# An audio tower on one core: the second attention's operand is split token by token and transposed by DMA instead of by TensorE

## The chip, the cores and the metric

The kernel is written for Trainium2 and runs on one core of one chip. The metric is the device time of one launch in microseconds (us). A profile is one execution, recorded by the hardware; its span runs from the first to the last instruction of the core.

## What is computed

32 audio clips of 40,000 samples go through a feature front and two transformer layers. Every clip is cut into 250 frames (tokens); a Fourier transform, mel filters, a logarithm and a projection make 192 channels per token. Then come four residual blocks, each on the layer norm of the running sum. The one this document is about is the second attention:

```python
def _L1_attn_ref(x, Wk, Wq, Wv):          # x: layernorm(h), one clip is 250 tokens x 192
    mean = jnp.mean(x, axis=(-2, -1), keepdims=True)
    var = jnp.mean(jnp.square(x - mean), axis=(-2, -1), keepdims=True)
    xn = (x - mean) * jax.lax.rsqrt(var + EPS)
    keys = jnp.einsum('bcd,od->bco', xn, Wk)
    queries = jnp.einsum('bcd,od->bco', xn, Wq)
    values = jnp.einsum('bcd,od->bco', xn, Wv)
    att = jax.nn.softmax(jnp.einsum('bid,bjd->bij', queries, keys), axis=-1)
    return jnp.einsum('bjd,bij->bid', values, att)
...
h = h + _L0_attn_ref(_layernorm(h, axis=-1), ...)     # stage B: first attention
h = h + _L0_ffn_ref(_layernorm(h, axis=-1), ...)      # stages C, X: 8 experts, best 2 per token
h = h + _L1_attn_ref(_layernorm(h, axis=-1), ...)     # stages N, D
h = h + _L1_ffn_ref(_layernorm(h, axis=-1), ...)      # stages E, O: switch, 8 experts, best one
```

## The kernel before

A clip's 250 tokens are held as two halves of 125 tokens on the partitions ("token-major", `[125, 2, 192]`). The work of one clip is cut into stages, and the program is a loop of 38 steps: in step j, stage A and L work on clip j, B on j-1, C and X on j-2, N on j-3, D on j-4, E on j-5 and O on j-6 (`STAGES`). So a step of the full pipeline does one clip's worth of every stage, for seven different clips. The loop is unrolled, and every engine has its own instruction stream, written out by hand; nothing reorders it. An engine executes its instructions strictly in the written order, and waits on semaphores (`pe_...`, `ac_...`, `ve_...`, `po_...` count what TensorE, ScalarE, VectorE and GpSimd have finished).

Precision comes from pairs of float16: an operand is its float16 rounding ("high") plus the float16 of what is left ("low"). A product takes five matmuls: high x high, high x low, low x high for channels 0 to 127, and two for channels 128 to 191, whose high and low parts share one "mixed" block of 128 rows (low on rows 0 to 63, high on 64 to 127).

The steps that the change touches, for stages N and D:

- ScalarE, stage N, L609: `y2` is the layer norm of `h2` (float32, token-major). It waits for the expert sum of the step before, and for the transposes that last read `y2`.
- TensorE, stage D, at the start of the next step: `split_transposes(bank_d, y2)`, four float32 transposes (L761 twice, L763 twice) into the accumulator bank `bank_d`.
- ScalarE, L547: copies the 128 x 500 result to `xn_s` as float16, high and mixed.
- VectorE, L1036 and L1037 (helper `low_parts`): subtracts to get the low parts. TensorE then waits for `ve_xnt`, and multiplies: L752 (`bank_d<-xn_s,qk_h`, ten matmuls), later the scores (L910) and the values (L745 `bank_d<-wv_h,xn_s`).

Around it, in the order of one step: TensorE transposes the frames of clip j (L808, waits for the frames' DMA), the operand of D, that of B (L771) and that of C (L761, L763, `bank_c`), then does stage O (L836 to L842), A (L847, L864), B (L854), D (L752) and the router of C (L745 `bank_c`). VectorE waits for that router's result at L1140 (`top`), then works through the top-2 choice, `neg_top` (L1142), the mixing weights, the low parts of E (L1036, L1037 `y_s<-bank_e`), the first expert pair (L1069, L1074), `neg_max` (L1198) and the switch's choice (`best` L1206 to `hot` L1219). TensorE waits for `hot` at L948.

GpSimd copies `h2` to `h3` for stage D (L439) once VectorE has written the output tile of stage O (L1126, `ve_out`), and right behind it adds `h0` and `y0` (L447). SyncE issues all DMAs: in a step, the load of the frames (L360), then, when VectorE has written it, the store of the output (L373).

Of the kernel before, what the change touches and what calls it, by code (L numbers as in the profile page):

```python
# [41 lines left out]
ALU = mybir.AluOpType  # L42
ACT = mybir.ActivationFunctionType
F32 = mybir.dt.float32
F16 = mybir.dt.float16
# [41 lines left out]
def tower(nc, x, dft, ident, iota, mel_w, dct_w, embed_w, attn_w, router_w, expert_w, wq, wk, wv,  # L87
# [4 lines left out]
    with ExitStack() as ctx:  # L92
# [98 lines left out]
        xn_s = sb("xn_s", [128, 3, TOKENS], F16)  # L191
# [43 lines left out]
        def halves(bank, rows, n):  # L235
# [9 lines left out]
        s_embed = sem("s_embed")  # L245
        s_frames = [sem(f"s_frames{i}") for i in range(2)]
# [5 lines left out]
        pe_clip, pe_y2t, pe_qk, pe_values, pe_scores_d, pe_probs_t, pe_mix_d = (  # L252
            sem(n) for n in ("pe_clip", "pe_y2t", "pe_qk", "pe_values", "pe_scores_d", "pe_probs_t", "pe_mix_d"))
# [5 lines left out]
        ac_y2, ac_xnt, ac_qk, ac_values, ac_probs_d, ac_probs_t = (  # L259
            sem(n) for n in ("ac_y2", "ac_xnt", "ac_qk", "ac_values", "ac_probs_d", "ac_probs_t"))  # L260
# [7 lines left out]
        ve_clip_var, ve_clip_rvar, ve_xnt, ve_values, ve_max_d, ve_probs_t = (  # L268
            sem(n) for n in ("ve_clip_var", "ve_clip_rvar", "ve_xnt", "ve_values", "ve_max_d", "ve_probs_t"))
# [78 lines left out]
        def _(sp):  # L348
# [3 lines left out]
            def step(j, par, clip):  # L352
                a, e = clip("A"), clip("O")
# [13 lines left out]
                if e is not None:  # L367
# [5 lines left out]
                    sp.dma_start(dst, out_sb[ep][:, :, :]).then_inc(s_stored[ep], 16)  # L373

# [7 lines left out]
        def _(pool):  # L382
# [132 lines left out]
        def _(act):  # L515
# [13 lines left out]
            def step(j, par, clip):  # L529
# [71 lines left out]
                if n is not None:  # L601
# [4 lines left out]
                    if old(n, 1):  # L606
                        act.wait_ge(pe_y2t, n)
# [3 lines left out]
                    last.then_inc(ac_y2, 1)  # L611
                if l is not None:
# [96 lines left out]
        def _(pe):  # L709
# [21 lines left out]
            def passes(act_s, act_g, parts, cols, toks):  # L731
                high, mixed, low = (act_s[:, n, toks] for n in range(3))
                if act_g is None:
                    last_act, kg = mixed, slice(0, 128)
                else:
                    kg = slice(0, KM if parts is w1_h else KG)
                    last_act = act_g[kg, toks]
# [49 lines left out]
            def step(j, par, clip):  # L787
# [590 lines left out]
```

## Time and profile before

| | before |
|---|---|
| time, median of 3 runs (lowest to highest) | 838.09 us (837.82 to 838.5) |
| time of the profiled execution | 837.42 us |
| its span | 835.6 us |
| busy: TensorE matmul, weight load | 769.5 us (92%), 681.8 us (82%) |
| busy: VectorE, ScalarE, GpSimd | 706.6 us (85%), 550.5 us (66%), 317.1 us (38%) |
| TensorE's mean granted clock | 0.981 of full |

PE is TensorE, PEld its weight load, DVE VectorE, ACT ScalarE, POOL GpSimd, SP SyncE. Around the span lie 1.8 us of the profiled execution's time. "Idle before" is time in which an engine stood still ahead of an instruction; "<-" names what ended it. A busy share of TensorE includes overlapped matmuls, so starts of consecutive rows tell more than durations.

### The profile page before, as it was taken

The page shows a single profiled execution, that of the slowest core. Times are in us where ns is not written, and L with a number is a line of the kernel's source. Part 1 is how long each engine was busy: PE and PEld are TensorE (multiplying, and loading weights), DVE is VectorE, ACT ScalarE, POOL GpSimd, SP SyncE. Part 2 cuts the span into 40 slices and gives each one's busy share as a digit, 9 for nine tenths or more (in the row PEclk, how much of TensorE's full clock was granted, in tenths as well). Part 3 has the DMA queues.
Part 4 walks back from the last instruction along what each step waited for, and adds up shares of the span by engine and source line. Part 5 has one row for each costly group of instructions (what it writes and reads, how often), then busy time and mean ns, then how long its engine had stood idle before and what let it go on. Part 6 is the DMA issues. An engine that isn't in the chain of part 4 may idle for free.

```text
span 835.6 us, 19129 instructions
## 1 busy us (share of the span) xinstructions
PE 769.5 (92%) x6420; PEld 681.8 (82%) x6420; DVE 706.6 (85%) x2711; ACT 550.5 (66%) x1316; POOL 317.1 (38%) x663
## 2 busy tenths in 40 slices
PE   5398999999999999999999999999999999999865
PEld 3276888888898888888889888888889888888754
DVE  1278899999999999999999999999999999998651
ACT  4446476776676777676677777676667677656653
POOL 2114244344444334333444344434444443433321
PEclk9999899999999999999999999999999999999995
DMA  3200000000000000000000000000000000000000
GB/s 97 71 7 10 1 1 16 15 16 16 15 14 7 13 15 16 15 16 16 15 16 6 12 15 15 16 16 16 15 16 10 9 13 16 11 10 11 11 14 15
DMA packets 19372, 13.69 MB, mean 16 GB/s; under 512 B 9224, under 2 KB 18816, under 8 KB 19274
## 3 DMA queue, kind: packets, MB, share of 16 engines
q1 hardware_dynamic: 19274, 12.47, 5.7%
q8 instruction: 51, 0.84, 0.4%
q14 instruction: 47, 0.39, 0.1%
HBM read 6.32 MB, written 6.14 MB: 15 GB/s over the span
## 4 chain that ended last, share of the span: by engine, by line
PE 55%; DVE 33%; issue 4%; DMA 3%; ACT 2%; POOL 1%; SPq 0%; DVEq 0%; ACTq 0%; POOLq 0%
PE bank_x L745 15%; PE bank_c L752 9%; DVE h L1069 4%; DMA expert_f<-in_expert_w 3%; PE bank_d L752 3%; DVE h L1074 3%; PE bank_b L854 2%; DVE neg_top L1142 2%; DVE qk_tl L1157 2%; DVE neg_max L1198 2%; PE bank_b L978 2%; PE bank_e L836 2%; PE bank_e L841 2%; PE bank_e L837 2%; DVE y_s L1037 2%
## 5 line engine op out<-in xcount | busy, mean ns | idle before, releaser
L745 PE MATMUL bank_x<-expert_h,y_s 128*125 128x384 f16 x1024 | 213.6, 331 | 3.2 <-DVE h L1074 3.0
L407 POOL TENSOR_SCALAR var_eps<-moments 125x2 f32<-125x2 f32 x128 | 30.3, 237 | 377.1 <-issue 306.4
L745 PEld LDWEIGHTS bank_x<-expert_h,y_s 128*125 128x125 f16 x1024 | 133.3, 138 | 29.7 <-DVE h L1074 8.9
L1069 DVE SCALAR_TENSOR_TENSOR h<-bank_x,mix_w,h 125x192 f32<-125x192 f32 x256 | 93.8, 406 | 3.0 <-PE bank_x L745 1.4
L411 POOL TENSOR_TENSOR rdev<-var_eps,minus_half 125x2 f32<-125x2 f32 x128 | 91.1, 712 | 10.7
L1074 DVE SCALAR_TENSOR_TENSOR h<-bank_x,mix_w,h 125x192 f32<-125x192 f32 x256 | 93.8, 408 | 0.0
L745 PE MATMUL bank_x<-expert_h,y_g 97*125 97x384 f16 x256 | 84.9, 332 | 0.0
L1043 DVE BATCH_NORM_STATS2 stats<-h 125x6 f32<-125x192 f32 x256 | 79.4, 352 | 6.4 <-ACT h L618 2.1
L752 PE MATMUL bank_c<-y_s,w_h 128*128 128x250 f16 x512 | 74.9, 275 | 4.1 <-ACT units_h L653 2.7
L752 PEld LDWEIGHTS bank_c<-y_s,w_h 128*128 128x128 f16 x512 | 50.6, 104 | 13.2 <-ACT units_h L653 3.7
L618 ACT ACTIVATE h<-bank_a 125x384 f32<-125x384 f32 x32 | 15.7, 490 | 61.4 <-PE bank_a L932 61.4
L1056 DVE TENSOR_SCALAR y<-h,moments,rdev 125x192 f32<-125x192 f32 x128 | 51.6, 444 | 3.7 <-POOL rdev L411 2.7
L836 PE MATMUL bank_e<-w_h,units_h 128*125 128x192 f16 x256 | 48.8, 250 | 1.2 <-ACT units_h L671 1.2
L837 PE MATMUL bank_e<-w_l,units_h 128*125 128x192 f16 x256 | 48.5, 249 | 0.0
L1050 DVE BATCH_NORM_AGGREGATE moments<-stats 125x2 f32<-125x6 f32 x256 | 32.0, 166 | 17.2 <-issue 0.4
L478 POOL TENSOR_TENSOR units_l<-units,units_h 128x500 f16<-128x500 f32 x32 | 36.4, 1137 | 22.6 <-ACT units_h L653 22.6
L671 ACT ACTIVATE units<-bank_c 128x500 f32<-128x500 f32 x32 | 18.8, 587 | 37.8 <-PE bank_c L752 37.8
L752 PE MATMUL bank_d<-xn_s,qk_h 128*128 128x250 f16 x320 | 40.2, 272 | 3.4 <-DVE xn_s L1037 3.4
L482 POOL TENSOR_TENSOR units_l<-units,units_h 128x500 f16<-128x500 f32 x32 | 38.6, 1205 | 11.5 <-ACT units_h L671 11.5
L676 ACT ACT_TABLE_LOAD x33 | 42.3, 1283 | 0.6
L627 ACT ACTIVATE probs_d<-bank_d,neg_max 125x250 f32<-125x250 f32 x64 | 29.4, 464 | 19.1 <-DVE neg_max L1198 19.1
L645 ACT ACT_TABLE_LOAD x32 | 41.1, 1283 | 0.6
(220 smaller groups left out, 2285.6 us busy)
## 6 DMA issues: line engine op xcount, KB each, us to landing
out<-out_sb SPq DMA_DIRECT2D x32, 187.5 KB
frame_sb<-in_x SPq DMA_DIRECT2D x32, 97.7 KB
expert_f<-in_expert_w SPq DMA_DIRECT2D x1, 768.0 KB
expert_f<-in_expert_w SPq DMA_DIRECT2D x1, 582.0 KB
w_sb<-in_w SPq DMA_DIRECT2D x1, 384.0 KB
w_f<-in_w SPq DMA_DIRECT2D x1, 256.0 KB
w_f<-in_w SPq DMA_DIRECT2D x1, 210.0 KB
wv_f<-in_wv SPq DMA_DIRECT2D x1, 192.0 KB, 27.8
```

The lines of the kernel that those rows point to most:

```text
L411: pool.tensor_tensor(rdev[k][:, :], var_eps[k][:, :], minus_half[0:T, :], ALU.pow).then_inc(po_rdev[k], 1)
L482: pool.tensor_tensor(units_l[:, 2:4, :], units[:, 2:4, :], units_h[:, 2:4, :], ALU.subtract).then_inc(po_units, 1)
L645: act.preload_act_table(ACT.Gelu)
L676: act.preload_act_table_set("natural_log_exp_and_others")
L745: last = pe.matmul(out_ap, a_, w_, start=(n == 0), stop=(n == len(five) - 1))
L752: last = pe.matmul(out_ap, w_, a_, start=(n == 0), stop=(n == len(five) - 1))
L836: pe.matmul(out_ap, units_h[:, u, half(t)], w2_h[:, u, :], start=(u == 0), stop=False)
L837: pe.matmul(out_ap, units_h[:, u, half(t)], w2_l[:, u, :], start=False, stop=False)
L1043: dve.bn_stats(stats[k][:, t, :], src[:, t, :]).then_inc(ve_own, 1)
L1056: last = dve.tensor_scalar(dst[:, t, 0:C], src[:, t, :], moments[k][:, t, 0:1], rdev[k][:, t:t + 1], ALU.subtract, ALU.mult)
L1069: dve.scalar_tensor_tensor(h2[xp][:, t, :], bank_x[t][0:T, 0:C], mix_w[xp][:, t, 2 * pair:2 * pair + 1], so_far[:, t, :], ALU.mult, ALU.ad ...
L1074: dve.scalar_tensor_tensor(h2[xp][:, t, :], bank_x[t][0:T, C:2 * C], mix_w[xp][:, t, 2 * pair + 1:2 * pair + 2], h2[xp][:, t, :], ALU.mult ...
```

## The change

The split into high and low parts moves from the transposed side to the token-major side, and from stage D to stage N. ScalarE writes the float16 high parts of `y2` into a new tile `xn_tok` (two copies behind L609: channels 0 to 127, then 128 to 191), VectorE subtracts twice to write the low parts beside them, and SyncE issues two DMA transposes, one for each half of the tokens, `[128, 384]` to `[128, 3, 128]` in float16, into `xn_t`, of which there are two, taken in turn. TensorE's matmuls of stage D read `xn_t` in place of `xn_s`. TensorE's four transposes, ScalarE's copy L547 and VectorE's two subtractions in stage D are gone, as is the tile `xn_s`. GpSimd clears `xn_tok` once at the start (768 float16 per partition).

```diff
-        xn_s = sb("xn_s", [128, 3, TOKENS], F16)
+        xn_tok = sb("xn_tok", [128, 2, 2 * C], F16)
+        xn_t = [sb(f"xn_t{i}", [128, 2, 3, 128], F16) for i in range(2)]
...
                     sp.dma_start(dst, out_sb[ep][:, :, :]).then_inc(s_stored[ep], 16)
+                if n is not None:
+                    sp.wait_ge(ac_xn, n + 1)
+                    sp.wait_ge(ve_xn, n + 1)
+                    if old(n, 2):
+                        sp.wait_ge(pe_values, n - 1)
+                    for t in range(2):
+                        sp.dma_start_transpose(xn_t[n % 2][:, t, :, :], xn_tok[:, t, :]).then_inc(s_xn[n % 2], 16)
...
+            pool.memset(xn_tok[:, :, :], 0.0)
...
-                if d is not None:
-                    act.wait_ge(pe_y2t, d + 1)
-                    act.activation(xn_s[:, 0:2, :], halves(bank_d, 128, TOKENS), ACT.Copy).then_inc(ac_xnt, 1)
...
                     last.then_inc(ac_y2, 1)
+                    act.wait_ge(ac_y2, n + 1)
+                    if old(n, 1):
+                        act.wait_ge(s_xn[(n - 1) % 2], 32 * ((n - 1) // 2 + 1))
+                    act.activation(xn_tok[0:T, :, C + KB:2 * C], y2[:, :, 0:KA], ACT.Copy)
+                    act.activation(xn_tok[0:T, :, C:C + KB], y2[:, :, KA:C], ACT.Copy).then_inc(ac_xn, 1)
...
-                if d is not None:
-                    pe.wait_ge(ac_y2, d + 1)
-                    if old(d, 1):
-                        pe.wait_ge(ve_probs_t, d)
-                    split_transposes(bank_d, y2).then_inc(pe_y2t, 1)
...
-                    pe.wait_ge(ve_xnt, d + 1)
+                    xn = xn_t[d % 2]
+                    pe.wait_ge(s_xn[d % 2], 32 * (d // 2 + 1))
+                    if old(d, 1):
+                        pe.wait_ge(ve_probs_t, d)
...
-                if d is not None:
-                    dve.wait_ge(ac_xnt, d + 1)
-                    low_parts(bank_d, xn_s).then_inc(ve_xnt, 1)
...
                     last.then_inc(ve_max_d, 1)
+                if n is not None:
+                    dve.wait_ge(ac_xn, n + 1)
+                    dve.tensor_tensor(xn_tok[0:T, :, 0:KA], y2[:, :, 0:KA], xn_tok[0:T, :, C + KB:2 * C],
+                                      ALU.subtract)
+                    dve.tensor_tensor(xn_tok[0:T, :, KA:C], y2[:, :, KA:C], xn_tok[0:T, :, C:C + KB],
+                                      ALU.subtract).then_inc(ve_xn, 1)
```

The order below is that of the written program, without times. VectorE, between the choice of the expert and the next one, before (`neg_max` is stage D's row maximum, `best` and `hot` are the switch's choice that TensorE waits for):

```order
883 L1074 SCALAR_TENSOR_TENSOR h_0<-bank_x,mix_w,h_0 125x192 [waits ve_pair] x2
884 L1198 TENSOR_REDUCE neg_max<-bank_d 125x1 [waits pe_scores_d]
885 L1198 TENSOR_REDUCE neg_max<-bank_d 125x1
886 L1206 MAX best<-bank_e 125x8 [waits pe_switch]
887 L1206 MAX best<-bank_e 125x8
888 L1208 TENSOR_SCALAR neg_best<-best 125x2 [waits ve_own]
```

and the same place with the change:

```order
883 L1088 SCALAR_TENSOR_TENSOR h_0<-bank_x,mix_w,h_0 125x192 [waits ve_pair] x2
884 L1208 TENSOR_REDUCE neg_max<-bank_d 125x1 [waits pe_scores_d]
885 L1208 TENSOR_REDUCE neg_max<-bank_d 125x1
886 L1214 TENSOR_TENSOR xn_tok<-y,xn_tok 125x2x128 [waits ac_xn]
887 L1216 TENSOR_TENSOR xn_tok<-y,xn_tok 125x2x64
888 L1223 MAX best<-bank_e 125x8 [waits pe_switch]
889 L1223 MAX best<-bank_e 125x8
```

The two subtractions now stand between `neg_max` and `best`; the two that stood at the start of a step, ahead of `y_s<-bank_c`, are gone. TensorE at the start of a step, before:

```order
548 L808 MATMUL bank_a<-ident_sb,frame_sb 100x125
549 L761 MATMUL bank_d<-ident_sb,y 128x125 [waits ve_probs_t,ac_y2]
550 L761 MATMUL bank_d<-ident_sb,y 128x125
551 L763 MATMUL bank_d<-ident_sb,y 128x125 x2
552 L771 MATMUL bank_b<-ident_sb,y_1 96x125 [waits ve_h1,ac_y0]
553 L771 MATMUL bank_b<-ident_sb,y_1 96x125 x3
554 L761 MATMUL bank_c<-ident_sb,y 128x125 [waits ac_gelu,ve_y1]
```

and with the change:

```order
536 L824 MATMUL bank_a<-ident_sb,frame_sb 100x125
537 L787 MATMUL bank_b<-ident_sb,y_1 96x125 [waits ve_h1,ac_y0]
538 L787 MATMUL bank_b<-ident_sb,y_1 96x125 x3
539 L777 MATMUL bank_c<-ident_sb,y 128x125 [waits ac_gelu,ve_y1]
540 L777 MATMUL bank_c<-ident_sb,y 128x125
```

The four transposes into `bank_d` are gone. SyncE over one step, with the change (before it, only the frames' load and the output's store alternate):

```order
40 L362 DMA frame_sb<-in_x 125x2x100 [waits pe_frames]
41 L375 DMA out<-out_sb 125x2x192 [waits ve_out]
42 L384 DMA_TRANSPOSE xn_t<-xn_tok 128x3x128 [waits pe_values,ve_xn,ac_xn]
43 L384 DMA_TRANSPOSE xn_t<-xn_tok 128x3x128
44 L362 DMA frame_sb<-in_x 125x2x100 [waits pe_frames]
```

The load of the next step's frames stands behind the two transposes, and so behind their wait for VectorE.

## Rows read from the trace of the kernel before

**Rows 1.** The page: the chain that ended last, by engine.

```profile
PE 55%; DVE 33%; issue 4%; DMA 3%; ACT 2%; POOL 1%; SPq 0%; DVEq 0%; ACTq 0%; POOLq 0%
```

**Rows 2.** Busy time by stretch, one step: length, PE, PEld, DVE, ACT, POOL (instructions).

```profile
404.03:427.36 23.33, 22.92 (x201) 20.73 (x200) 21.69 (x85) 16.61 (x41) 9.76 (x20) 1.00 0.06 14
```

**Rows 3.** The chain that ended last, one step: start us, us, what.

```profile
404.41 0.21 PE bank_d L761 x2
404.62 0.21 PE bank_d L763 x2
...
410.64 0.54 PE bank_c L745 x10
...
411.27 0.26 DVE top L1140 x2
...
411.55 0.71 DVE neg_top L1142
...
417.37 0.17 DVE best L1206 x2
...
418.38 0.46 PE bank_e L948 x2
...
427.52 0.21 PE bank_a L808 x2
```

**Rows 4.** VectorE in order of time, start of a step: start us, us, what, idle.

```profile
407.08 0.38 DVE L1036 TENSOR_TENSOR xn_s<-bank_d,xn_s 128x250 f16<-128x250 f32 x1
407.48 0.42 DVE L1037 TENSOR_TENSOR xn_s<-bank_d,xn_s 64x250 f16<-64x250 f32 x1
...
409.80 0.74 DVE L1126 SCALAR_TENSOR_TENSOR out_sb<-bank_e,route_prob,h 125x192 f32<-125x192 f32 x2
410.57 0.41 DVE L1133 TENSOR_TENSOR log_s<-log_mel,log_s 40x250 f16<-40x250 f32 x1
```

**Rows 5.** VectorE's operations with two operands in SBUF: ns min/median/max; then two in order.

```profile
L1133 DVE TENSOR_TENSOR log_s<-log_mel,log_s x32: 412/414/736, 10.8 to 713.8; 40x250 f16<-40x250 f32 x32
```

```profile
418.05 0.19 DVE L1215 TENSOR_TENSOR hot<-iota_sb,best_at 125x32 f32<-125x32 f32 x1
418.15 0.17 DVE L1219 TENSOR_TENSOR hot<-iota_sb,best_at 125x16 f32<-125x16 f32 x1
```

**Rows 6.** GpSimd's copy and addition, and VectorE's neg_top, in three steps.

```profile
410.67 0.68 POOL L439 COPY h<-h 125x384 f32<-125x384 f32 x1 [1.13 <-issue]
...
411.32 0.93 POOL L447 TENSOR_TENSOR h<-h,y 125x384 f32<-125x384 f32 x1
```

```profile
365.09 0.17 DVE L1142 TENSOR_SCALAR neg_top<-top 125x2 f32<-125x2 f32 x1
365.11 0.94 POOL L447 TENSOR_TENSOR h<-h,y 125x384 f32<-125x384 f32 x1
```

```profile
L1142 DVE TENSOR_SCALAR neg_top<-top x32: 168/732/752, 49.1 to 760.7; 125x2 f32<-125x2 f32 x32
```

**Rows 7.** ScalarE behind the layer norm of stage N.

```profile
413.75 0.97 ACT L609 ACTIVATE y<-h,shift,rdev 125x192 f32<-125x192 f32 x2
416.52 0.49 ACT L618 ACTIVATE h<-bank_a 125x384 f32<-125x384 f32 x1 [1.80 <-PE bank_a L932]
```

**Rows 8.** SyncE's load of the frames, and DMA (last columns: share of 16 engines, GB/s).

```profile
410.89 0.46 SPq L360 DMA_DIRECT2D frame_sb<-in_x  x1
```

```profile
411.00:412.00 1.00, 1.00 (x11) 0.92 (x11) 0.70 (x3) 0.35 (x1) 1.00 (x2) 1.00 0.20 43
...
414.00:415.00 1.00, 1.00 (x10) 0.77 (x8) 0.92 (x5) 0.72 (x2) 0.00 (x0) 1.00 0.36 98
```

**Rows 9.** GpSimd clears a tile at the start.

```profile
1.23 0.42 POOL L388 MEMSET embed_h<- 104x384 f16 x1
```

**Rows 10.** The chain near the end.

```profile
778.63 0.42 DVE xn_s L1037
...
794.29 0.48 ACT xn_s L547
```

More of the change, by code:

```diff
@@ L245, in tower @@
         s_embed = sem("s_embed")
+        s_xn = [sem(f"s_xn{i}") for i in range(2)]
         s_frames = [sem(f"s_frames{i}") for i in range(2)]
@@ L251, in tower @@
         pe_y1t, pe_router, pe_expert = (sem(n) for n in ("pe_y1t", "pe_router", "pe_expert"))
[L252 to L253 removed]
+        pe_clip, pe_qk, pe_values, pe_scores_d, pe_probs_t, pe_mix_d = (
+            sem(n) for n in ("pe_clip", "pe_qk", "pe_values", "pe_scores_d", "pe_probs_t", "pe_mix_d"))
         pe_y3t, pe_switch, pe_hot_t, pe_hidden, pe_out = (
@@ L258, in tower @@
             sem(n) for n in ("ac_frame_t", "ac_power", "ac_log", "ac_y0t", "ac_probs_b", "ac_y1g", "ac_top_exp"))
-        ac_y2, ac_xnt, ac_qk, ac_values, ac_probs_d, ac_probs_t = (
-            sem(n) for n in ("ac_y2", "ac_xnt", "ac_qk", "ac_values", "ac_probs_d", "ac_probs_t"))
+        ac_y2, ac_xn, ac_qk, ac_values, ac_probs_d, ac_probs_t = (
+            sem(n) for n in ("ac_y2", "ac_xn", "ac_qk", "ac_values", "ac_probs_d", "ac_probs_t"))
         ac_h0, ac_y0, ac_y3g, ac_route_exp, ac_mask, ac_hot_t, ac_gelu = (
@@ L267, in tower @@
         ve_log, ve_y1s, ve_y3s, ve_qk = (sem(n) for n in ("ve_log", "ve_y1s", "ve_y3s", "ve_qk"))
-        ve_clip_var, ve_clip_rvar, ve_xnt, ve_values, ve_max_d, ve_probs_t = (
-            sem(n) for n in ("ve_clip_var", "ve_clip_rvar", "ve_xnt", "ve_values", "ve_max_d", "ve_probs_t"))
+        ve_clip_var, ve_clip_rvar, ve_xn, ve_values, ve_max_d, ve_probs_t = (
+            sem(n) for n in ("ve_clip_var", "ve_clip_rvar", "ve_xn", "ve_values", "ve_max_d", "ve_probs_t"))
         ve_h3, ve_y3, ve_best, ve_hot, ve_out = (
@@ L352, in step @@
             def step(j, par, clip):
-                a, e = clip("A"), clip("O")
+                a, n, e = clip("A"), clip("N"), clip("O")
                 if a is not None:
@@ L606, in step @@
                     if old(n, 1):
-                        act.wait_ge(pe_y2t, n)
+                        act.wait_ge(ve_xn, n)
                     for t in range(2):
@@ L731, in passes @@
             def passes(act_s, act_g, parts, cols, toks):
-                high, mixed, low = (act_s[:, n, toks] for n in range(3))
                 if act_g is None:
+                    low, mixed, high = (act_s[:, toks, n, 0:T] for n in range(3))
                     last_act, kg = mixed, slice(0, 128)
                 else:
+                    high, mixed, low = (act_s[:, n, toks] for n in range(3))
                     kg = slice(0, KM if parts is w1_h else KG)
@@ L905, in step @@
                     for t in range(2):
-                        five = [(qk_th[:, 0, half(t)], xn_s[:, 0, :]), (qk_th[:, 0, half(t)], xn_s[:, 2, :]),
-                                (qk_tl[:, 0, half(t)], xn_s[:, 0, :]), (qk_th[:, 1, half(t)], xn_s[:, 1, :]),
-                                (qk_tl[:, 1, half(t)], xn_s[:, 1, :])]
+                        low, mixed, high = (xn_t[d % 2][:, :, n, 0:T] for n in range(3))
+                        five = [(qk_th[:, 0, half(t)], high), (qk_th[:, 0, half(t)], low),
+                                (qk_tl[:, 0, half(t)], high), (qk_th[:, 1, half(t)], mixed),
+                                (qk_tl[:, 1, half(t)], mixed)]
                         for i, (q_, k_) in enumerate(five):
@@ L940, in step @@
                     for t in range(2):
-                        last = token_major(halves(bank_d2, T, C)[:, t, :], xn_s, None, wv_h,
-                                           slice(0, C), half(t))
+                        last = token_major(halves(bank_d2, T, C)[:, t, :], xn_t[d % 2], None, wv_h,
+                                           slice(0, C), t)
                     last.then_inc(pe_values, 1)
```

4 lines of the change are left out of this document (2 added, 2 removed).

## The prediction

> **What bounds the kernel now.** I read the page first: the chain that ended last is TensorE for 55% and VectorE for 33% of the span [rows 1], so neither engine alone is the bound. In the steady part one step lasts 23.33 us, in which TensorE stands at 22.92 us busy and VectorE at 21.69, while ScalarE (16.61) and GpSimd (9.76) have room [rows 2]. The chain in order of time shows how the two share the step [rows 3]. TensorE finishes the router of stage C at 410.64 + 0.54 = 411.18; VectorE takes over at 411.27 with `top`, works without a gap of its own through `neg_top`, the mixing weights and the row maximum, starts the switch's `best` at 417.37 and ends with `hot`; TensorE goes on at 418.38 with the transposes of `hot` (L948), and carries the chain alone through the start of the next step until the next router. So the step is a ring of two arcs: a VectorE arc of 7.2 us (411.18 to 418.38), in which TensorE has less than 7.2 us of work and waits, and a TensorE arc of 23.33 - 7.20 = 16.13 us, in which VectorE has work that need only be done by its end. An operation counts only by the arc in which it stands on the arc's own engine. That is the key to this change, since it takes VectorE's subtractions out of TensorE's arc and puts them into VectorE's own.
>
> **What the change removes.** TensorE's four transposes stand in TensorE's arc, at 404.41 and 404.62, two in each row, 0.21 us a row [rows 3]: 0.43 us of each step with the rounding. ScalarE's copy L547 stands beside them, on an engine with 6.7 us free in the step; its removal is worth nothing there. VectorE's two subtractions run from 407.08 to 407.48 + 0.42 = 407.90 [rows 4], 0.82 us in TensorE's arc. They aren't on the ring; VectorE merely arrives earlier at the router. It then meets the log of stage A (L1133, 410.57 [rows 4]), which waits for ScalarE and that for TensorE, and waits there for some tenths; no direct gain.
>
> **What it adds, on VectorE.** The two new subtractions stand between `neg_max` and `best`, in VectorE's arc. They have 256 and 128 elements on 125 partitions, both operands in SBUF. The nearest rows are L1133 (250 elements, 414 ns) and L1215 (32 elements, 0.19 us) [rows 5]: about 1.01 ns an element over a foot of 0.16 us. That gives 0.42 and 0.29 us as durations, 0.71 together. But back to back they overlap: L1219 starts 0.10 us after L1215, which lasts 0.19 [rows 5], so 0.09 us of each is hidden, and the pair takes 0.53. Against it, the old pair started 0.40 us apart with a first duration of 0.38 [rows 4], no overlap at all. The bounds are 0.53 and 0.71. I take 0.56, the value by the row of the same form (both operands in SBUF, the same 125 partitions), and 0.03 for the extra wait. What they wait for, ScalarE's high parts, is there: the layer norm ends at 413.75 + 0.97 = 414.72; the two copies are no longer than the 0.97 us of the two layer-norm instructions, so they end by 415.7, and `neg_max` is over at 417.3. ScalarE's next instruction L618 stood idle 1.80 us before 416.52 [rows 7]; that idle time hides the copies, and if it were gone they would cost up to 0.97.
>
> **What moves with it: neg_top.** This is the term that decides the sign. `neg_top` works on two elements per partition; at its fastest it takes 168 ns, but its median is 732 [rows 6]. In the ring it takes 411.55 to 412.26 [rows 3], and it ends just when GpSimd's addition L447 ends, 411.32 + 0.93 = 412.25 [rows 6]. In the one step where it started before the addition (365.09 against 365.11), it took 0.17 us [rows 6]. So it waits for GpSimd to let go of something that the two share. When the addition starts is set by VectorE: GpSimd stood 1.13 us idle before the copy L439 at 410.67, which waits for `out_sb`, written from 409.80 to 410.54 [rows 4, 6], and the addition follows the copy. With 0.82 us of subtractions gone ahead of `out_sb` and 0.42 us of transposes gone ahead of the router, the pair on GpSimd ends 0.40 us earlier against the router. `out_sb` isn't held by anything else: the 0.82 is less than GpSimd's 1.13 us of idle time. `top` starts 0.09 us behind the router as before, `neg_top` starts 0.37 behind it, and the addition ends 1.07 - 0.40 = 0.67 behind it instead of 1.07. `neg_top` ends 0.40 us earlier. Bounds: 0 (something else holds the copy or the addition), and 0.73 - 0.17 = 0.56 (no wait left). I take 0.39.
>
> **What it adds, on SyncE's queue.** The transposes are issued when VectorE's subtractions end, 1.0 us before TensorE's L948, so near 417.4 on the old clock. TensorE needs the operand at L752, in the next step behind stage O and B: some 15 us later, so a transpose may take long. Tighter is what queues behind them: the load of the next frames, issued at 410.89 today [rows 8], now behind both transposes, and needed by L808 at 427.36 [rows 2, 3]. From 417.4 that leaves 9.9 us. The load takes 0.46 to issue, and frames and output together were on the DMA engines from 411 to 415, at a share of 0.20 to 0.36 [rows 8]: at most 4.1 us for 285 KB. 9.9 - 0.46 - 4.1 = 5.3 us are left for the two transposes, 192 KB. At the rate of those two transfers they take 192/285 x 4.1 = 2.8 us. No DMA transpose stands in this trace; from below it costs nothing, and from above a rate twice as bad gives 5.5 us, just at the edge. I take 0, hidden.
>
> The Trainium skill (VectorE: DVE Perf Modes, "The three transpose paths") speaks against the change: a 128 x 128 transpose takes 1309 ns by DMA and 390 on TensorE, which it recommends where the result may land in PSUM. On TensorE the trace has 0.21 us for two [rows 3], far less than that page. By its figure the six blocks of a clip are an estimated 6 x 1.31 = 7.9 us if they run one after another, 2.6 us over the 5.3, and the sum would be some 70 us slower. The same skill (Advanced Engine Details and Errata, "X-Bar Transpose (TRN2)") has transposes as fast as plain copies, which would be the 2.8 us above. No row here tells them apart.
>
> **The ends of the program.** Clearing `xn_tok` (768 elements) stands ahead of the issue of the weights: 384 elements took 0.42 [rows 9], so 0.73 to 0.84; I take 0.73, once. In steps 3 and 4 VectorE is the limit: twice 0.56 added, 0.82 removed, +0.3. Near the end VectorE's old subtractions are in the chain itself (778.63), and so is ScalarE's copy (0.48 at 794.29) [rows 10]: for three short steps I count 0.82 - 0.56, 0.82 - 0.50 and 0.4 of gain, -1.0 us together. The ends cancel.
>
> **The sum.** Per full step -0.43 - 0.39 + 0.56 = -0.26 us; steps 5 to 31 are full, 27 x -0.26 = -7.0. Ends +0.73 + 0.3 - 1.0 = 0. The profiled execution took 837.42, so 830.4; it lay 0.7 below the median of the runs, so 831.0 us. A time within 0.2% (1.7 us) of before can't be told from no change.
>
> **The rivals.**
>
> *Main case (0.57): 828 to 835.* With 0.53 for the pair and 0.56 for `neg_top`, -0.46 a step or -12; with 0.71 and 0.39, -0.11 a step or -3. The likely middle is 828 to 835.
>
> *A. neg_top keeps its wait (0.20): slower.* GpSimd's addition doesn't move against the router, or ends on `top` in another way. For it: the copy waits for three things, of which the profile names none ("issue"). Against it: 0.13 us between the end of `out_sb` and the copy's start, in a step in which GpSimd was idle. Per step -0.43 + 0.56 = +0.13, or +3.5 us: 841.6. With 0.71, +0.28 a step: 845.7. It decides as soon as `neg_top` gains less than 0.13 us. At about that gain the result is no change; I give that 0.08 of its own.
>
> *B. The transposes are slow, and the frames come late (0.13): much slower.* It decides from 5.3 us for both; each further microsecond costs one in TensorE's arc, 27 us in all. At 7 us for both, 1.7 x 27 = 46 on top: 877. For it: no row shows a transpose. Against it: the engines are idle otherwise, and the load has half a step of room.
>
> *C. It does less than it says (0.02).* TensorE's arc is held by something behind the transposes, a wait for ScalarE or `po_units`; then 0.43 is lost, and it is as A.
>
> **How the numbers follow.** Faster: the main case 0.57 plus 0.02 from A with a small pair. Same: 0.09, between main and A. Slower: the rest of A, B and C, 0.32. The range from 827.5 to 845 leaves out B (0.13) and the low end of the main case (0.05); the main case alone is 828 to 835.
>
> **What the changed kernel's profile would show.** The step: 23.07 us between two L808. TensorE: no instruction between L808 and L771, and no wait at the frames or at the ten matmuls of stage D. VectorE: the new pair takes 0.56 us from start to `best`; `neg_top` falls from 0.73 to about 0.35. GpSimd's addition ends 0.67 us behind the router. SyncE: both transposes issued behind `ve_xn`, and landed within 5 us. Wrong would make it: `neg_top` at 0.7 with the pair at 0.6 (A), TensorE idle before L808 for DMA (B), or a new wait of VectorE for `ac_xn`.

## The result

The changed kernel takes 825.68 us (median of 4 runs, 825.13 to 825.84); beside it the kernel before took 838.25. The ratio is 0.9849 with an interval of 0.9832 to 0.9866, so the change makes it 1.5% faster. The prediction said faster, 831.0 us, with a range from 827.5: the direction holds, the size doesn't, and the time lies below the range. The profiled execution took 825.84 us, with a span of 824.0 against 835.6: 11.6 us less, where I had worked out 7.0. It lay 0.2 above the median of its kernel, where the old kernel's lay 0.8 below; that is why the medians are 12.6 apart.

One step of the changed kernel, as in [rows 2], by the view of busy time:

```profile
404.29:427.29 23.00, 22.39 (x198) 20.32 (x197) 21.09 (x84) 16.75 (x42) 9.74 (x20) 1.00 0.10 23
```

The step is 23.00 us against 23.33, so it gained 0.33 where the sum had 0.26. VectorE at the start of the step in order of time, the counterpart of [rows 3, 4], and then its new pair up to `hot`:

```profile
404.61 0.55 DVE L1143 TENSOR_TENSOR log_s<-log_mel,log_s 40x250 f16<-40x250 f32 x1 [0.35 <-ACT log_s L590]
405.43 0.25 DVE L1150 MAX8 top<-bank_c 125x8 f32<-125x8 f32 x2 [0.27 <-PE bank_c L761]
405.71 0.27 DVE L1152 TENSOR_SCALAR neg_top<-top 125x2 f32<-125x2 f32 x1
405.89 0.08 DVE L1155 MATCH_VALUE_LOAD top_at<-top,bank_c 125x8 f32 x1
...
411.00 0.41 DVE L1214 TENSOR_TENSOR xn_tok<-y,xn_tok 125x256 f16<-125x256 f32 x1
411.33 0.29 DVE L1216 TENSOR_TENSOR xn_tok<-y,xn_tok 125x128 f16<-125x128 f32 x1
411.53 0.24 DVE L1223 MAX8 best<-bank_e 125x8 f32<-125x8 f32 x2
...
412.41 0.17 DVE L1236 TENSOR_TENSOR hot<-iota_sb,best_at 125x16 f32<-125x16 f32 x1
```

The pair takes 411.00 to 411.53, 0.53 us. From `neg_top` to the next instruction it is 0.18 us. Before, it was 0.64, from 411.55 [rows 3] to this row of the same view:

```profile
412.19 0.08 DVE L1145 MATCH_VALUE_LOAD top_at<-top,bank_c 125x8 f32 x1
```

GpSimd's copy and addition of the same step, the counterpart of [rows 6]:

```profile
404.38 0.51 POOL L451 COPY h<-h 125x384 f32<-125x384 f32 x1 [0.30 <-issue]
404.85 1.10 POOL L459 TENSOR_TENSOR h<-h,y 125x384 f32<-125x384 f32 x1
```

The addition ends at 405.95, and `neg_top` is through at that moment (405.98). The addition took 1.10 us here in place of 0.93: `log_s`, which lies between it and the copy, takes 0.55 us in place of its usual 0.41. The router's last row on TensorE ends at 405.33, 0.62 us earlier:

```profile
405.13 0.20 PE L761 MATMUL bank_c<-router_h,y_g 97*125 97x8 f16 x1
```

On SyncE's queue, where [rows 8] had the frames' load alone, both transposes are issued in 2.48 us, then the frames:

```profile
411.69 2.48 SPq L384 DMA_TRANSPOSE xn_t<-xn_tok  x2
414.21 0.47 SPq L362 DMA_DIRECT2D frame_sb<-in_x  x1
```

The transposes land 2.4 us after their issue (median). TensorE takes up the frames here:

```profile
421.61 0.38 PE L824 MATMUL bank_a<-ident_sb,frame_sb 125*100 125x125 f32 x2
```

That is 9.9 us behind the issue of the transposes, as I had counted, and 7.4 us behind that of the load. In the full steps TensorE waits neither for the transposes nor for the frames.

Two arcs, measured: I call V the time from the start of `top` to the start of the second `hot` instruction on VectorE, and T the rest of the step. Before, V = 418.15 - 411.27 = 6.88 and T = 23.33 - 6.88 = 16.45. After, V = 412.41 - 405.43 = 6.98 and T = 23.00 - 6.98 = 16.02. So T fell by 0.43, the four transposes, and V rose by 0.10: the pair less `neg_top`'s gain is 0.53 - 0.46 = 0.07, and the other 0.03 is spread over the starts of the rows between them.

The rest of the 11.6 us lies outside the steady steps. The starts of steps 4 and 5 on TensorE, before and then after:

```profile
77.34 0.38 PE L808 MATMUL bank_a<-ident_sb,frame_sb 125*100 125x125 f32 x2
101.09 0.38 PE L808 MATMUL bank_a<-ident_sb,frame_sb 125*100 125x125 f32 x2
```

```profile
79.15 0.38 PE L824 MATMUL bank_a<-ident_sb,frame_sb 125*100 125x125 f32 x2
100.40 0.38 PE L824 MATMUL bank_a<-ident_sb,frame_sb 125*100 125x125 f32 x2
```

The changed kernel is 1.81 us behind at the start of step 4 and 0.69 ahead at that of step 5, so step 4 alone gave 2.50. Steps 5 to 31 gave 8.9, 0.33 each. From step 32 on, by the starts of `hot`'s transposes, it gained 2.05 more, 1.49 of that in step 32 (22.33 us against 23.82).

### The profile page after: what moved, and what is told of

Read it like the earlier page. It is cut to its first block and busy times, and to the rows that moved or that the text cites. A ratio compares the mean times of both kernels' runs of the same rounds, so it can differ in the third digit from the quotient of the medians.

```text
span 824.0 us, 19033 instructions
## 1 busy us (share of the span) xinstructions
PE 749.2 (91%) x6292; PEld 665.5 (81%) x6292; DVE 688.5 (84%) x2711; ACT 555.0 (67%) x1348; POOL 316.9 (38%) x664
## 3 DMA queue, kind: packets, MB, share of 16 engines
HBM read 6.32 MB, written 6.14 MB: 15 GB/s over the span
## 5 line engine op out<-in xcount | busy, mean ns | idle before, releaser
L678 ACT ACTIVATE y<-h,shift,rdev 125x192 f32<-125x192 f32 x64 | 31.5, 539 | 14.9 <-POOL shift L437 14.2
```

## Experiments

Every kernel was timed beside the kernel before on the same chip, whose median was 838.25 us beside the changed kernel and 837.2 to 837.4 beside the others; the ratios take that in. The steps are read between two stores of the output in the steady part, V and T as above.

| kernel | V us | T us | step us | median us | ratio (interval) |
|---|---|---|---|---|---|
| before | 6.88 | 16.45 | 23.33 | 838.25 | 1 |
| changed | 6.98 | 16.02 | 23.00 | 825.68 | 0.9849 (0.9832 to 0.9866) |
| four_pe | 6.88 | 16.67 | 23.55 | 840.19 | 1.0037 (1.0025 to 1.0049) |
| pool_late | 7.43 | 16.02 | 23.45 | 836.94 | 1.0001 (0.9991 to 1.0011) |
| before_swap | 6.34 | 16.43 | 22.77 | 822.43 | 0.9829 (0.9813 to 0.9846) |
| pool_swap | 6.86 | 16.03 | 22.89 | 823.04 | 0.9842 (0.9827 to 0.9857) |
| pair_late | 6.67 | 16.70 | 23.37 | 833.39 | 0.9959 (0.9947 to 0.9971) |
| late_swap | 6.32 | 17.24 | 23.56 | 839.00 | 1.0028 (1.0017 to 1.0040) |
| before_free | 6.33 | 16.45 | 22.78 | 820.52 | 0.9796 (0.9783 to 0.9810) |
| after_free | 6.87 | 16.02 | 22.89 | 819.36 | 0.9794 (0.9779 to 0.9808) |
| late_free | 6.33 | 16.39 | 22.72 | 814.20 | 0.9724 (0.9710 to 0.9737) |
| pair_later | 6.34 | 16.99 | 23.33 | 836.81 | 0.9996 (0.9986 to 1.0005) |
| before_fill | | | 23.33 | 834.99 | 0.9978 (0.9968 to 0.9988) |
| dma_more | | | 22.97 | 825.56 | 0.9883 (0.9862 to 0.9904) |

### The transposes on TensorE: four_pe

```diff
+                if d is not None:
+                    if old(d, 1):
+                        pe.wait_ge(ve_probs_t, d)
+                    for i in range(4):
+                        pe.transpose(bank_d[:, i * T:(i + 1) * T], ident_sb[0:T, :], ident_sb[0:T, 0:T])
                 if b is not None:
                     pe.wait_ge(ac_y0, b + 1)
```

> The changed kernel with four transposes of a constant added on TensorE between the frames' transposes and y0's, where the old kernel had those of y2; their result in bank_d is read by nobody. Theory (TensorE's start of a step lies on the ring): +0.43 us in each of 28 steps, so about 837.7 us. Rival (TensorE has slack there, and the gain came from VectorE alone): 825.7 within 0.2%.

It took 840.19 us, 2.5 more than the theory had, and its step is 0.55 longer than the changed kernel's. TensorE's start of a step is on the ring, as the theory says; the rival falls. The 0.12 above 0.43 goes with a new meeting. Here `log_s` starts 0.20 us behind GpSimd's addition, takes 1.00 us in place of 0.41, and `top` no longer waits for TensorE but for it. VectorE, then GpSimd:

```profile
412.27 1.00 DVE L1148 TENSOR_TENSOR log_s<-log_mel,log_s 40x250 f16<-40x250 f32 x1 [0.80 <-ACT log_s L590]
413.30 0.25 DVE L1155 MAX8 top<-bank_c 125x8 f32<-125x8 f32 x2
```

```profile
412.07 0.93 POOL L459 TENSOR_TENSOR h<-h,y 125x384 f32<-125x384 f32 x1
```

The router ended at 412.99, so `top` starts 0.31 us behind it, where the kernel before has 0.10: T is 0.22 longer than the old kernel's. `neg_top`, now behind the addition, takes 0.17, and V is 0.10 shorter than the changed kernel's.

### neg_top and GpSimd's addition: pool_late, before_swap, pool_swap

```diff
+                    pool.tensor_copy(h_more[dp][:, :, :], h2[dp][:, :, :])
                     pool.tensor_copy(h3[dp][:, :, :], h2[dp][:, :, :]).then_inc(po_h3, 1)
```

> The changed kernel with GpSimd's copy to h3 done twice (once into a tile that nobody reads), so that its addition to h1 starts and ends about 0.51 us later, at about 406.46 where the step's router ends at about 405.4. Theory (neg_top waits out that addition): neg_top takes 0.64 again in place of 0.18 and each of some 28 steps is 0.46 longer: about 838.5 us. Rival (neg_top's gain has another cause, or is not on the ring): 825.7 within 0.2%.

In before_swap the two blocks of GpSimd change places (the waits of each go with it), in the kernel before; pool_swap does the same to the changed kernel.

```diff
-                if d is not None:
-                    pool.wait_ge(ve_combined, 8 * d + 8)
...
-                    pool.tensor_copy(h3[dp][:, :, :], h2[dp][:, :, :]).then_inc(po_h3, 1)
                 if b is not None:
                     pool.wait_ge(ac_y0, b + 1)
...
                     pool.tensor_tensor(h1[bp][:, :, :], h0[bp][:, :, :], y0[bp][:, :, 0:C],
                                        ALU.add).then_inc(po_h1, 1)
+                if d is not None:
+                    pool.wait_ge(ve_combined, 8 * d + 8)
...
+                    pool.tensor_copy(h3[dp][:, :, :], h2[dp][:, :, :]).then_inc(po_h3, 1)
```

> The kernel before with one edit: GpSimd's addition to h1 stands ahead of its copy to h3, so that the addition ends 0.51 us earlier and the copy runs where the addition's end was. Theory A (neg_top waits for the addition, a copy with one operand does not hold it): -0.46 us in each of 27 steps, about 825.8 us against 838.25, with nothing else of the change in it. Theory B (VectorE's instruction waits for whatever GpSimd runs then, copies too): 838.25 within 0.3%.

> The changed kernel with GpSimd's addition to h1 ahead of its copy to h3, as in before_swap. Theory (what is left of neg_top's wait, 0.10 us of 0.18, goes, and the change is worth by itself -0.43 on TensorE and +0.53 on VectorE): a step of about 22.9 us against 23.00, about 822.5 us; so no better than before_swap's 822.4, in which nothing else of the change stands. Rival (the copy, or the addition that is now 1.1 us earlier, meets another VectorE instruction, log_s or y2's): 825.7 or above.

In pool_late, VectorE in order of time, and below it GpSimd:

```profile
411.05 0.73 DVE L1154 TENSOR_SCALAR neg_top<-top 125x2 f32<-125x2 f32 x1
411.69 0.08 DVE L1157 MATCH_VALUE_LOAD top_at<-top,bank_c 125x8 f32 x1
```

```profile
410.82 0.93 POOL L461 TENSOR_TENSOR h<-h,y 125x384 f32<-125x384 f32 x1
```

The addition runs until 411.75, and `neg_top`'s successor starts at 411.69: V is 0.45 longer, as expected, T is the same, and the whole gain of the change is gone (836.94 us for the theory's 838.5; ratio 1.0001). Then before_swap, which has nothing of the change, VectorE and GpSimd again:

```profile
403.66 0.17 DVE L1142 TENSOR_SCALAR neg_top<-top 125x2 f32<-125x2 f32 x1
403.73 0.08 DVE L1145 MATCH_VALUE_LOAD top_at<-top,bank_c 125x8 f32 x1
```

```profile
401.62 0.93 POOL L439 TENSOR_TENSOR h<-h,y 125x384 f32<-125x384 f32 x1
402.79 0.69 POOL L448 COPY h<-h 125x384 f32<-125x384 f32 x1 [0.24 <-issue]
```

The addition is over before `out_sb`'s store starts, and `neg_top` gives back 0.57 us instead of the 0.46 that the change brought. V falls by 0.54, T stays, and the kernel takes 822.43 us, 3 us under theory A's 825.8, which had counted on 0.46. It is as fast as the changed kernel with the same swap (pool_swap, 823.04, near its theory's 822.5; the intervals of the two ratios overlap). The rows don't settle my theories A and B: the copy ended at 403.48 and never met `neg_top`. before_free does, below.

In pool_swap V is 0.52 longer than in before_swap and T 0.40 shorter. So with the pair where it stands the change is worth nothing in a step by itself: +0.53 on VectorE, -0.43 on TensorE.

### Where the pair stands: pair_late, late_swap, before_free, after_free, late_free, pair_later

pair_late moves VectorE's pair out of V, behind `hot`; late_swap adds the swap.

```diff
-                if n is not None:
-                    dve.wait_ge(ac_xn, n + 1)
-                    dve.tensor_tensor(xn_tok[0:T, :, 0:KA], y2[:, :, 0:KA], xn_tok[0:T, :, C + KB:2 * C],
-                                      ALU.subtract)
...
                 if e is not None:
                     dve.wait_ge(pe_switch, e + 1)
...
+                if n is not None:
+                    dve.wait_ge(ac_xn, n + 1)
+                    dve.tensor_tensor(xn_tok[0:T, :, 0:KA], y2[:, :, 0:KA], xn_tok[0:T, :, C + KB:2 * C],
+                                      ALU.subtract)
...
                 if b is not None:
                     dve.wait_ge(pe_mix_b, b + 1)
```

> The changed kernel with VectorE's two new subtractions moved out of the VectorE arc: they stand right behind `hot`, ahead of `rsum_b`. Theory (two arcs, and the pair costs its 0.53 us in the VectorE arc): a full step falls from 23.00 to 22.47 us, 27 steps give -14.3, so about 811.5 us against 825.7. Rival 1 (the pair only changes arcs, since mix_b and all that follows on VectorE is then 0.53 later and the next step's y1 with it): 825.7 within 0.3%. Rival 2 (the transposes now start 7 us later, their frames' load with them, and TensorE waits for frames): slower than 825.7.

> pair_late and pool_swap together. In pair_late the step was 23.37 us: the pair's 0.53 came off the VectorE arc and was given back by y1's normalization, 1.74 us in place of 0.91 behind GpSimd's two units_l subtractions, and by pick_hot, 0.53 in place of 0.19 behind the addition. Theory (every such give-back is a GpSimd instruction with two operands): the swap frees neg_top and pick_hot (-0.34, -0.02), y1 stays held: a step of about 23.0, 825 us. Rival (the pair's place sets the ring and y1's wait lies off it): a step of 22.5 or less, about 812 us.

The theory failed in both: pair_late is 833.39 us where it had 811.5, late_swap 839.00 where it had 825. In pair_late VectorE has no idle time at all from one step's `log_s` to the next, and two of its instructions are longer than in the changed kernel. The view by time, VectorE and then GpSimd:

```profile
410.29 0.53 DVE L1160 TENSOR_TENSOR pick_hot<-iota_sb,top_at 125x32 f32<-125x32 f32 x1
...
423.98 1.74 DVE L1070 TENSOR_SCALAR y<-h,moments,rdev 125x192 f32<-125x192 f32 x2
```

```profile
409.82 0.95 POOL L459 TENSOR_TENSOR h<-h,y 125x384 f32<-125x384 f32 x1
...
423.33 1.14 POOL L490 TENSOR_TENSOR units_l<-units,units_h 128x500 f16<-128x500 f32 x1
424.47 1.13 POOL L494 TENSOR_TENSOR units_l<-units,units_h 128x500 f16<-128x500 f32 x1
```

In the changed kernel `pick_hot` takes 0.19 and y1's normalization 0.91, because there the two `units_l` leave a gap of 0.16 us between them, in which its second half gets through. Here they follow each other at once. VectorE arrives later against ScalarE, which frees the second one. VectorE has the same instructions in both kernels, so its step can be added up: 0.83 + 0.34 us more for these two, 0.10 less for `neg_top` and 0.14 less for `log_s`, and the 0.35 + 0.27 = 0.62 us of idle time that the changed kernel had are used up. That is +0.31 of the measured +0.37. The idle time was all that the move could have saved. In late_swap `pick_hot` is back at 0.19, but `log_s`, at 0.95, now meets the addition, and `y1` stays held (1.75). VectorE, then GpSimd:

```profile
411.78 0.95 DVE L1143 TENSOR_TENSOR log_s<-log_mel,log_s 40x250 f16<-40x250 f32 x1
```

```profile
411.52 0.93 POOL L451 TENSOR_TENSOR h<-h,y 125x384 f32<-125x384 f32 x1
```

The three free kernels take GpSimd's long instructions out of the way, with two waits:

```diff
+                    if c is not None:
+                        pool.wait_ge(ve_mix_w, c + 1)
                     pool.tensor_tensor(h1[bp][:, :, :], h0[bp][:, :, :], y0[bp][:, :, 0:C],
                                        ALU.add).then_inc(po_h1, 1)
...
+                    if b is not None:
+                        pool.wait_ge(ve_y1, b + 1)
                     pool.wait_ge(ac_gelu, 2 * e + 1)
                     pool.tensor_tensor(units_l[:, 0:2, :], units[:, 0:2, :],
```

> The kernel before with GpSimd's larger two-operand instructions moved to stretches in which VectorE works from PSUM: its addition to h1 waits for mix_w, its two units_l subtractions wait for y1's normalization. Theory (a VectorE instruction on SBUF operands waits out such a GpSimd instruction, and neg_top's 0.55 us and y1's 0.24 us of a 23.33 us step are that): about 22.54 us a step, -21 us in 27 steps, about 816 us. Rival (later GpSimd results are waited for, or only neg_top's wait was on the ring): 822.4 as before_swap, or above.

> The changed kernel with the same two GpSimd edits as before_free. Theory (with no GpSimd meeting on either side, the change is worth -0.43 on TensorE and +0.53 on VectorE, +0.10 us a step): about 22.66 us a step, 2.7 us above before_free, about 818.5. Rival (the change is worth -0.33 us a step by itself, as its own result says): 9 us below before_free.

> pair_late with the same two GpSimd edits as before_free: the pair behind `hot`, and no GpSimd meeting. Theory (the pair's place decides its price; in pair_late y1's 0.83 us and pick_hot's 0.34 us behind GpSimd hid it): y1 takes 0.67 us, and the step is 0.53 us shorter than after_free's or stops at what VectorE needs in all, about 21.9 us by its own instructions: between 21.9 and 22.2 us, so 804 to 811 us. Rival (VectorE's order decides nothing, since the pair behind `hot` delays mix_b and y1 as much): the time of after_free.

before_free's step is 22.78, as before_swap's, and not the expected 22.54: `neg_top` gave its 0.55, while y1's 0.24 (0.66 us in place of 0.90) did not shorten the step. In it the addition (406.44 to 407.38) lies beside VectorE instructions with one operand in PSUM (`y_s<-bank_e`), and they keep their 0.41 and 0.42 us. But `log_s` met the copy, VectorE and then GpSimd:

```profile
402.75 0.76 DVE L1137 TENSOR_TENSOR log_s<-log_mel,log_s 40x250 f16<-40x250 f32 x1
```

```profile
402.73 0.50 POOL L439 COPY h<-h 125x384 f32<-125x384 f32 x1 [1.13 <-issue]
```

It starts 0.02 us behind the copy and takes 0.76; in before_swap it started 0.10 ahead of the copy, took its 0.41, and the copy took 0.69 in place of 0.50. So a copy holds VectorE too, and the one that starts first wins: theory B. In after_free V is 0.54 longer and T 0.43 shorter than in before_free, a step 0.11 longer, as expected (the step itself, 22.89, isn't the expected 22.66). The times don't show it (819.36 against 820.52): in the two traces 27 such steps cost 3.0 us, but step 4 is 2.9 us shorter in after_free (20.85 against 23.76; before_free had the low clock there, told of below), and from step 32 on it gains 2.0 more.

late_free is the fastest kernel of all, 814.20 us, 2.8% under before and, by the ratios, 1.3% under the changed kernel, though not at its theory's 804 to 811 us. With the same GpSimd waits, its step is 0.06 us shorter than before_free's, the kernel without the change: that, 1.6 us in 27 steps, is what the change is worth in the steps with the pair in this place; the rest of the 6.3 us between the two lies at the ends, 2.9 of it in step 4. V is 6.33, all of the pair's price gone, but T is 16.39 in place of 16.02, so 0.37 of 0.54 comes back. TensorE's weight load of the next experts shows where:

```profile
411.38 0.52 PEld L765 LDWEIGHTS bank_x<-expert_h,y_s 128*125 128x125 f16 x4 [0.34 <-DVE h L1092]
```

The `h` combinations stand behind the pair and are 0.53 later. pair_later puts the pair behind them, ahead of `clip_var_eps`, and moves the memset of `xn_tok` behind `pool.wait_ge(s_ones, 1)`.

> late_free with the pair moved once more, from right behind `hot` to behind the second pair of `h` combinations, ahead of `clip_var_eps`; and, apart from that, the memset of xn_tok moved behind the one that the first loads wait for (-0.7 us at the start). In late_free the VectorE arc was 6.33 us, as in before_free, but TensorE's was 16.39 against after_free's 16.03, and TensorE's next experts waited 0.34 us for the `h` that the pair had delayed. Theory (the pair costs only where the next thing that TensorE waits for stands right behind it): 6.33 + 16.03 = 22.36 us a step, about 804 us. Rival (another VectorE result behind the pair, y1's transposes or the next `h`, has less than 0.53 us to spare): between 22.4 and 22.9 us, 805 to 819 us.

Both cases were wrong: 836.81 us. In this place the pair is done at 422.5, and what waits is SyncE's queue. SyncE, then TensorE:

```profile
422.67 2.48 SPq L384 DMA_TRANSPOSE xn_t<-xn_tok  x2
425.19 0.47 SPq L362 DMA_DIRECT2D frame_sb<-in_x  x1
```

```profile
428.31 0.42 PE L828 MATMUL bank_a<-ident_sb,frame_sb 125*100 125x125 f32 x2 [0.69 <-DMA frame_sb<-in_x]
```

The frames' load is issued at 425.19, and TensorE starts with the frames 3.12 us later, after standing idle for 0.69. That is my old rival B, reached by another way: not slow transposes, but late ones. The ring is then VectorE's pair, transposes, load, frames. The memset's part did as expected: the first load of the attention group is issued at 4.40 us in place of 5.09, and step 1 starts at 19.16 in place of 19.84.

### The low clock in step 4, and the queue's slack: before_fill, dma_more

```diff
+                    if first(j, 4):
+                        for i in range(8):
+                            pe.transpose(bank_e[0:T, 0:T], ident_sb[0:T, 0:T], ident_sb[0:T, 0:T])
                     pe.wait_ge(ve_xnt, d + 1)
```

> The kernel before with eight transposes of a constant into bank_e, a bank that nobody uses yet, in step 4 alone, where TensorE sat idle for 1.05 us ahead of QK. In the profile of before the granted clock was then 0.50 in this step, and the step took 23.75 us against 21.25 after the change. Theory (the idle stretch brings the low clock): 1.00 throughout step 4, the step about 2.4 us shorter, about 836.0 us against 838.2. Rival 1 (the idle stretch is not what brings it, it comes anyway): 0.50 again, 838.2. Rival 2 (the clock is full, but the step is set by other waits): 838.2 with the clock at 1.00.

Step 4 by the view of stretches, the last three columns being the granted clock, the share of DMA and GB/s; first the kernel before, then before_fill:

```profile
82.00:86.00 4.00, 2.95 (x21) 2.43 (x21) 2.46 (x6) 1.52 (x4) 3.06 (x7) 0.69 0.00 0
86.00:90.00 4.00, 4.00 (x15) 3.19 (x15) 3.24 (x18) 1.56 (x6) 0.00 (x0) 0.50 0.01 2
```

```profile
82.00:86.00 4.00, 3.92 (x36) 3.47 (x36) 3.41 (x14) 2.02 (x6) 3.29 (x8) 1.00 0.00 0
86.00:90.00 4.00, 3.57 (x28) 3.16 (x27) 3.55 (x15) 1.85 (x7) 0.00 (x0) 1.00 0.00 2
```

The ten matmuls of stage D in step 4, before and in before_fill:

```profile
83.23 1.98 PE L752 MATMUL bank_d<-xn_s,qk_h 128*128 128x250 f16 x10 [1.05 <-DVE xn_s L1037]
```

```profile
83.44 1.24 PE L752 MATMUL bank_d<-xn_s,qk_h 128*128 128x250 f16 x10
```

In the kernel before, the clock is at 0.50 of full, the lower of TensorE's two levels (1.2 of 2.4 GHz), from 84 to 90 us (by windows of 1 us, 0.77 from 83 to 84). Before it fell, TensorE had waited 1.05 us for `xn_s`; the ten matmuls took 1.98 us. With the eight transposes in that gap the clock is 1.00, the ten take 1.24, and step 4 lasts 21.26 us in place of 23.75. The whole kernel gained 2.5 us of span and 2.2 of time (0.9978, interval 0.9968 to 0.9988): the first theory. The changed kernel has 1.00 there and 1.24 as well, and no wait before the ten.

But the gap alone doesn't bring the low clock: before_swap has the same 1.05 us of idle time there and 1.00, and before_free, with 0.70 of idle time, has 0.50. The traces differ one step earlier. From 66 to 68 us, in step 3, the granted clock is 0.62 in before, 0.56 in before_free and 0.68 in before_fill, and 1.00 in before_swap and in the changed kernel. Of the four kernels with the old code, before and before_free, low in step 3 and without the filling, were low again in step 4; before_swap, not low in step 3, wasn't. The kernels pool_late, late_free and dma_more were low in step 3 too (0.71 to 0.81 from 68 to 72 us), but have the new code, and 1.00 in step 4. What brings it in step 3 is open.

Nor does every execution of the old kernel seem to have it. Of the 17 timed beside pair_late, six show a mean granted clock of 0.987 and take 835.6 to 836.1 us, nine show 0.981 to 0.983 and take 837.2 to 838.2. The two stretches of low clock in the trace of before lower its mean by an estimated 0.006 (from the windows of 4 us, 5.2 of the 835.6 us are missing), which is the difference between 0.981 and 0.987. In which steps the others were low, no trace shows. So the 2.5 us are shown for executions like the traced one; that all executions have them to gain is not shown.

```diff
+                        sp.dma_start_transpose(xn_more[:, t, :, :], xn_tok[:, t, :]).then_inc(s_more[n % 2], 16)
                     for t in range(2):
                         sp.dma_start_transpose(xn_t[n % 2][:, t, :, :], xn_tok[:, t, :]).then_inc(s_xn[n % 2], 16)
```

> The changed kernel with each clip's DMA transposes issued twice on SP's queue (the first two into a tile that nobody reads), so that the operand lands and the frames' load starts about 2.5 us later. Theory (5.3 us of slack for the transposes ahead of the frames' load, 15 us for the operand): 825.7 within 0.2%. Rival (the frames' load or the operand has little slack): frames' transposes of each step wait, up to +2.5 us in each of 28 steps.

It took 825.56 us with a step of 22.97. Its frames' load is issued at 416.57 in place of 414.21, 4.8 us ahead of TensorE's use at 421.37, and nobody waits for it. The transposes were hidden with room for a second pair.

## Why the prediction was right in direction and wrong in size

- **The ring of two arcs** is right and carries numbers. That V and T add up to the step is how T is defined; what counts is that T stays put while V goes from 6.33 to 7.43: 16.43 to 16.45 with TensorE's transposes (before, before_swap, before_free), 16.02 or 16.03 without (the changed kernel, pool_late, pool_swap, after_free). It is longer in five kernels: where VectorE has no idle time left (pair_late, late_swap), where `log_s` runs past the router (four_pe), and where something is queued behind the pair (late_free, pair_later).
- **-0.43 for TensorE's transposes**: measured 0.43.
- **+0.56 for the pair**: 0.53, the lower of my bounds. The overlap between two such instructions was the whole answer, and the 0.03 for a wait wasn't there.
- **-0.39 for `neg_top`**: -0.46. The addition ended 0.62 us behind the router, not 0.67, and that although `log_s` made it 0.17 longer, a meeting that I had not looked for. The mechanism, which carried the sign, is shown by pool_late and before_swap. The Trainium skill (SBUF — State Buffer, "Who interferes with whom") has it as a rule: a VectorE instruction with two SBUF inputs, or one that can run in a two-port mode, and a GpSimd instruction that reads SBUF exclude each other for the whole instruction, and the one that starts first wins. The trace agrees: 0.76 against 0.41 us for `log_s` 0.02 us behind the copy. `neg_top` has one input in SBUF; that it runs in a two-port mode no run shows, only that it waits.
- **These two sizes** make the full step -0.33 and not -0.26; in 27 steps that is 1.9 us of the missing 4.6. My own bounds had the case (0.53 and up to 0.56, -0.46 a step, 12 us), but I cut the main case at 828 and the range at 827.5 for it. It belonged in, though that it comes to about 826, next to the measured time, is luck: the steps gave 8.9 and the ends 2.7. The missing 1.9 us alone would have given 829.1 us.
- **"The ends cancel"** is the step that failed, together with the undersized step above. It had +0.73, +0.3 and -1.0. The memset's 0.73 was right (0.69 by pair_later). Step 4 was to lose 0.15 and gained 2.50, because the granted clock of 0.50 that the old kernel had there went away. It stood in the trace (0.69 and 0.50 in the rows above), and I had read no window of step 4. With the clock full in the old code (before_fill), step 4 takes 21.26 us against the changed kernel's 21.25. The steps up to the start of step 4 lost 1.81, 0.7 of it by the memset and 0.54 in step 3 (16.76 us before, 17.30 after), near the 0.56 of the pair; the remaining 0.6 isn't explained, and the start of step 2 alone differs by 0.4 between before and before_fill, which are the same program up to there. From step 32 on the gain was 2.05 against my 1.0. In step 32 the old kernel's y1 normalization met both `units_l` back to back. VectorE's row before, then after:

```profile
729.02 1.72 DVE L1056 TENSOR_SCALAR y<-h,moments,rdev 125x192 f32<-125x192 f32 x2
```

```profile
719.06 0.91 DVE L1070 TENSOR_SCALAR y<-h,moments,rdev 125x192 f32<-125x192 f32 x2
```

That this 0.81 us is the cause of half of step 32's gain is read from the rows. before_free bears it out: there y1 takes 0.66 us in this step, and the step 22.36 us, against 1.72 and 23.41 in before_swap. All in all the ends gave 2.7 us where I had 0. This alone would have given 828.3 us, still in the range; both together give 826.4, outside it.

- **Rival A** (`neg_top` keeps its wait, 841.6 us) didn't come, but pool_late built it: a step of 23.45, 0.12 above before where I had 0.13. Its 836.94 us lies under my 841.6 mostly by what the ends give; the kernel before took 0.9 us less beside it than the 838.09 that I had started from.
- **Rival B**: the six blocks took 2.48 us to issue, and each of the two transposes landed 2.4 us behind its own issue, so the second some 3.6 us behind the first one's issue (an estimate from 411.69, 412.9 and the 2.4), within the 5.3; dma_more shows the room, pair_later its end. The estimate of 7.9 us that I had worked out from the Trainium skill's 1309 ns (VectorE: DVE Perf Modes, "The three transpose paths") is off by a factor of about three against the time on the queue, and of about two against the landing, for these 128 x 384 transposes. The 2.8 us that I had worked out from the rate of the frames and the output is nearer.
- **Rival C** falls with four_pe.

The change looks like a gain of moving work from TensorE to DMA. The runs show otherwise: in a step that is worth -0.43 and costs +0.53. The step's gain is that GpSimd's addition slipped 0.45 us out of `neg_top`'s way, since the change took 0.82 us of VectorE's work ahead of it and 0.43 of TensorE's ahead of the router. Swapping two blocks on GpSimd does that more fully, with nothing of the change in it: a step of 22.77 us against 23.00, and 822.43 us (the intervals of the two ratios, 0.9813 to 0.9846 and 0.9832 to 0.9866, overlap).

## What to carry to other kernels

Before pricing a moved instruction, list for VectorE which of its instructions have all operands in SBUF and which GpSimd instructions run beside them; a shift of 0.45 us of the one against the other was worth 0.46 us a step here, as much as the work that the change removed (0.43). Then look at each queue that stands behind the moved one, SyncE's too, for the time that its last entry has left: with the frames' load issued 7.4 us ahead of TensorE's use (414.21 for 421.61), or 4.8 us (dma_more), nobody waited; in pair_later it was issued 2.4 us before TensorE was free for the frames, and TensorE stood idle for 0.7. And read the granted clock of every stretch, the warm-up steps too, since a clock of one half in 6 us of one step cost 2.5 us.

## What the runs showed of the hardware that I had not expected

- A GpSimd copy with one operand holds a VectorE instruction on SBUF operands as its addition does, and is held by it: `log_s` 0.76 in place of 0.41 us when it starts 0.02 behind, the copy 0.69 in place of 0.50 when it starts 0.10 behind. VectorE instructions with one operand in PSUM and one in SBUF kept their 0.41 and 0.42 us beside the addition (before_free).
- Of a pair of VectorE instructions, the second gets through between two GpSimd instructions that lie 0.16 us apart (0.91 us for both halves of y1, and the second GpSimd instruction takes 1.24 us in place of 1.14); without that gap each half waits out one of them (1.74 and 1.72).
- Two DMA transposes of 128 x 384 float16 elements from SBUF to SBUF cost 2.48 us on SyncE's queue, five times the 0.47 of the frames' load behind them.
